# Context projections placed between the items of the token projections, and query and key parts stored once

### Which function is being tuned?

```python
x = x + L0_xattn(layernorm(x), ctx)       # causal self-attention + attention to ctx, summed, @ Wp + bp
x = x + L0_ffn(layernorm(x))              # 8 experts, the best 2, gated
x = x + L1_xattn(layernorm(x), ctx, ctx)  # attention to ctx alone
x = block_forward(x)                      # causal self-attention with rope, then 8 experts with a capacity

# in both layers with a context:
kc, vc = ctx @ Wck + bck, ctx @ Wcv + bcv           # (16, 1601, 128)
attc = einsum('bhqd,bhkd->bhqk', qc, kc) / sqrt(8)
y    = einsum('bhqk,bhkd->bhqd', softmax(attc), vc)
```

### What was edited?

It has two halves. In a and c, the context's work (`ctx_*`) loses its stage, its loops become plain calls for each sequence, and the list `c.order` puts sequence n of the context ("X") between the projections' items ("P"): two ahead of all, one after every second transpose item, one after every third product. It takes PSUM banks 4 to 7, the projections 0 to 3; its buffers move to arenaA, to free parts of arenaB and into kst. The rows of ones in kst (padding for the maximum rows) can't be set ahead any more, and come from kss by two transfers at the start of the attention. The other half: the projections store three parts instead of six terms, and the attention loads each of a query's six terms by a transfer of its own (8 rows x 2 heads x 256) and the self-attention's keys by three transfers (24, 16 and 8 rows). In a quad of part a that makes 36 loads of keys and queries where there were 12, in c 18 for 8, in d 18 for 4.

```diff
+RUNS_K = ((0, 3), (3, 2), (5, 1))
...
-        qs_d = scratch("qs_d", [H, ROWS, TOK], BF16)
-        ks_d = scratch("ks_d", [H, ROWS, TOK], BF16)
+        qs_d = scratch("qs_d", [H, 3, D, TOK], BF16)
+        ks_d = scratch("ks_d", [H, 3, D, TOK], BF16)
...
+            nbanks = 4 if c.cross else 8
...
         def proj_pe(pe, c):
-            for i, o in enumerate(c.items):
+            for what, i in c.order:
+                if what == "X":
+                    ctx_pe(pe, c, i)
+                    continue
+                o = c.items[i]
...
         def proj_act(act, c):
+                if what == "X":
+                    while pending:
+                        middle(pending.pop(0))
+                    ctx_act(act, c, i)
+                    continue
...
         def proj_sp(sp, c):
                     sp.wait_ge(c.pj.low, o.q + 1)
-                    dst, terms = c.stores[o.p]
                     buf = o.q // 2 % 3
-                    for t in range(6):
-                        sp.dma_start(dst[:, D * t:D * (t + 1), (o.ch - 1) * 512:(o.ch + 1) * 512],
-                                     q_parts[buf][:, terms[t], :]).then_inc(c.pj.stored[buf], 16)
+                    for a in range(3):
+                        sp.dma_start(c.stores[o.p][:, a, :, (o.ch - 1) * 512:(o.ch + 1) * 512],
+                                     q_parts[buf][:, a, :]).then_inc(c.pj.stored[buf], 16)
...
+        def beside(c):
+
+            order, n, took = [("X", 0), ("X", 1)], 2, 0
+            for i, o in enumerate(c.items):
+                order.append(("P", i))
+                took += o.kind != "T"
+                if n < B and (o.ch % 2 if o.kind == "T" else took % 3 == 0):
+                    order.append(("X", n))
+                    n += 1
+            return order + [("X", k) for k in range(n, B)]
...
+        def ctx_sp(sp, c, i):
+            s, r, n = c.cx, i % 2, B * c.turn + i
+            if i + 2 < B:
+                sp.wait_ge(s.filled, 8 * n + 8)
+                ctx_load(sp, c, i + 2)
+            sp.wait_ge(s.low, 4 * n + 4)
+            for p in range(3):
+                sp.dma_start(kx_d[i, :, p], k_parts[r][:, p, :]).then_inc(s.stored[r], 16)
+            sp.wait_ge(s.vout, 4 * n + 4)
+            full = (KT - 1) * P
+            sp.dma_start(vx_d[i, 0:full].rearrange("(t p) c -> p t c", p=P), v_st[r][:, 0:KT - 1, :]).then_inc(s.stored[r], 16)
+            sp.dma_start(vx_d[i, full:TC], v_st[r][0:KLAST, KT - 1, :]).then_inc(s.stored[r], 16)
...
-            if c.cross:
-                for tile in (kst, kss)[0:c.ns]:
-                    for e in range(2):
-                        put(pool.memset(tile[64 * e + 32:64 * e + 64, :, :, :], 1.0))
+            if c.name == "a":
+                for e in range(2):
+                    put(pool.memset(kss[64 * e + 32:64 * e + 64, :, :, :], 1.0))
...
             def quad_loads(b, g):
+                    def keys(dst, parts):
+                        for t, n in RUNS_K:
+                            sp.dma_start(dst[r0 + D * t:r0 + D * (t + n), g, :, :],
+                                         parts[heads(g, e), 0:n].rearrange("h p d n -> (p d) h n")).then_inc(q, 16)
+
+                    def queries(dst, parts):
+                        for t, a in enumerate(TERMS_Q):
+                            sp.dma_start(dst[r0 + D * t:r0 + D * (t + 1), g, :, :],
+                                         parts[heads(g, e), a, :, col].rearrange("h d n -> d h n")).then_inc(q, 16)
+
                     if c.cross:
-                        kx = kx_d[b]
-                        for t, n in ((0, 3), (3, 2), (5, 1)):
-                            sp.dma_start(kst[r0 + D * t:r0 + D * (t + n), g, :, :],
-                                         kx[heads(g, e), 0:n].rearrange("h p d n -> (p d) h n")).then_inc(q, 16)
-                        sp.dma_start(qst[r0:r0 + ROWS, g, :, :],
-                                     qx_d[heads(g, e), :, col].rearrange("h r n -> r h n")).then_inc(q, 16)
+                        keys(kst, kx_d[b])
+                        queries(qst, qx_d)
                     if c.self_:
-                        sp.dma_start(qss[r0:r0 + ROWS, g, :, :],
-                                     qs_d[heads(g, e), :, col].rearrange("h r n -> r h n")).then_inc(q, 16)
-                        sp.dma_start(kss[r0:r0 + ROWS, g, :, :],
-                                     ks_d[heads(g, e), :, col].rearrange("h r n -> r h n")).then_inc(q, 16)
+                        queries(qss, qs_d)
+                        keys(kss, ks_d[:, :, :, col])
...
+            if c.cross:
+                one_row = kss[:, :, :, :].rearrange("p g j n -> p (g j n)")[:, 0:TC]
+                for e in range(2):
+                    sp.dma_start(kflat[64 * e + ROWS:64 * e + ROWSM, :].rearrange("p (g n) -> p g n", n=TC),
+                                 one_row[64 * e + 52:64 * e + 55, :].unsqueeze(1).to_broadcast([3, 2 * QUADS, TC])).then_inc(ones_in, 16)
```

More of the change, by code:

```diff
@@ L59 @@
 TERMS_Q = (0, 0, 0, 1, 1, 2)
-TERMS_K = (0, 1, 2, 0, 1, 0)
+RUNS_K = ((0, 3), (3, 2), (5, 1))
 ROWS = 6 * D
@@ L157, in build @@
         q_t2 = arenaB[:, 12288:12800]
[L158 to L162, removed]
+        cx = [arenaA[:, TC * i:TC * (i + 1)] for i in range(2)]
+        k_parts = [arenaA[:, 3202 + 2402 * i:3202 + 2402 * (i + 1)].bitcast(BF16)[:, 0:3 * TC].rearrange(
             "p (a n) -> p a n", a=3) for i in range(2)]
[L164 to L167, removed]
+        k_res = [arenaB[:, 10752 + SC * i:10752 + SC * (i + 1)] for i in range(4)]
+        v_st = [kflat[:, 2 * KT * C * i:2 * KT * C * (i + 1)].bitcast(F32).rearrange("p (t c) -> p t c", t=KT) for i in range(2)]
         kx_d = scratch("kx_d", [B, H, 3, D, TC], BF16)
         vx_d = scratch("vx_d", [B, TC, C], F32)
-        qx_d = scratch("qx_d", [H, ROWS, TOK], BF16)
-        qs_d = scratch("qs_d", [H, ROWS, TOK], BF16)
-        ks_d = scratch("ks_d", [H, ROWS, TOK], BF16)
+        qx_d = scratch("qx_d", [H, 3, D, TOK], BF16)
+        qs_d = scratch("qs_d", [H, 3, D, TOK], BF16)
+        ks_d = scratch("ks_d", [H, 3, D, TOK], BF16)
         res_d = scratch("res_d", [P, TILES, C], F32)
@@ L184, in build @@
         phase_done = sem("phase_done")
+        ones_in = sem("ones_in")
         loaded = sem("loaded")
@@ L275, in proj_plan @@
                     bank += 1
-                banks = [(bank + k) % 8 for k in range(n)]
+                banks = [(bank + k) % nbanks for k in range(n)]
                 bank += n
@@ L376, in low @@
                                   ALU.subtract).then_inc(c.pj.low, 1)
-            for i, o in enumerate(c.items):
+            if c.cross:
+                ctx_ones(dve, c)
+            for what, i in c.order:
+                if what == "X":
+                    while pending:
+                        low(pending.pop(0))
+                    ctx_dve(dve, c, i)
+                    continue
+                o = c.items[i]
                 if o.kind == "T":
@@ L429, in proj_sp @@
             n = 0
-            for o in c.items:
+            for what, i in c.order:
+                if what == "X":
+                    ctx_sp(sp, c, i)
+                    continue
+                o = c.items[i]
                 if o.kind in "QR" and o.q % 2:
                     sp.wait_ge(c.pj.low, o.q + 1)
-                    dst, terms = c.stores[o.p]
                     buf = o.q // 2 % 3
-                    for t in range(6):
-                        sp.dma_start(dst[:, D * t:D * (t + 1), (o.ch - 1) * 512:(o.ch + 1) * 512],
-                                     q_parts[buf][:, terms[t], :]).then_inc(c.pj.stored[buf], 16)
+                    for a in range(3):
+                        sp.dma_start(c.stores[o.p][:, a, :, (o.ch - 1) * 512:(o.ch + 1) * 512],
+                                     q_parts[buf][:, a, :]).then_inc(c.pj.stored[buf], 16)
                     n = o.q // 2 + 1
@@ L440, in proj_sp @@
                 if n > i:
-                    sp.wait_ge(c.pj.stored[i], 96 * ((n - i + 2) // 3))
+                    sp.wait_ge(c.pj.stored[i], 48 * ((n - i + 2) // 3))
+            if c.cross:
+                for r in range(2):
+                    sp.wait_ge(c.cx.stored[r], 80 * (B // 2) * (1 + c.turn))
         def stores_wait(eng, c, o):
             if o.q >= 6 and o.q % 2 == 0:
-                eng.wait_ge(c.pj.stored[o.q // 2 % 3], 96 * (o.q // 6))
+                eng.wait_ge(c.pj.stored[o.q // 2 % 3], 48 * (o.q // 6))
         def q_part(o, a):
@@ L462, in ctx_sems @@
             return r
[L464 to L520, removed]
@@ L522, in ctx_dve, with ctx_pe @@
-        def ctx_dve(dve, c):
+        def beside(c):
[7 more added lines that the diff above has]
+            return order + [("X", k) for k in range(n, B)]
+        def ctx_pe(pe, c, i):
+            s, r, n = c.cx, i % 2, B * c.turn + i
+            if i == 0:
+                pe.wait_ge(s.one, 4 * (1 + c.turn))
+                pe.wait_ge(loaded, c.loaded)
```

(83 more changed lines are left out.)

### What did one profiled run look like?

One profiled execution on the slowest core, in us unless ns is written; L12 is line 12 of the kernel. 1 busy time (PEld: TensorE's weight loads), 2 busy tenths in 40 slices (PEclk: granted clock), 3 DMA queues, 4 the chain that ended last, 5 costly groups with the idle time before them and its releaser, 6 DMA issues. The chain is left out here.

```text
span 4143.8 us, 93113 instructions
## 1 busy us (share of the span) xinstructions
PE 3314.1 (80%) x35884; PEld 1685.0 (41%) x35884; DVE 3085.4 (74%) x4633; ACT 2633.3 (64%) x5178; POOL 787.9 (19%) x1763
## 2 busy tenths in 40 slices
PE   4659999999999997099365989999999975888247
PEld 2433443444344444088243333333333322555246
DVE  7458998999899994166745979899999968555424
ACT  3538887888778886066253878888888872444135
POOL 4001111111111110634400000000000000444354
PEclk9879999999999997599687999999999987999578
DMA  4882444444444421121187253332333214111213
GB/s 145 270 218 47 75 75 74 74 74 79 73 74 76 71 54 67 42 56 47 51 273 196 51 93 63 79 58 54 58 53 58 53 36 136 42 42 36 81 27 98
DMA packets 364509, 344.95 MB, mean 83 GB/s; under 512 B 38376, under 2 KB 301479, under 8 KB 363192
## 3 DMA queue, kind: packets, MB, share of 16 engines
q1 hardware_dynamic: 355000, 326.93, 35.2%
q0 software_dynamic: 9088, 12.28, 0.9%
HBM read 192.02 MB, written 152.49 MB: 83 GB/s over the span
## 5 line engine op out<-in xcount | busy, mean ns | idle before, releaser
L868 ACT ACTIVATE arenaA<-psum 128x512 f32<-128x512 f32 (+2 forms) x3840 | 2031.7, 580 | 606.1 <-PE psum L771 406.4
L892 DVE TENSOR_REDUCE mp<-psum 128x2 f32<-128x802 f32 x2048 | 1968.0, 992 | 208.3 <-PE psum L723 160.1
L723 PE MATMUL psum<-kst,arenaA 48*128 48x401 bf16 x4096 | 1015.6, 346 | 136.2 <-DVE mp L892 75.1
L771 PE MATMUL psum<-arenaA,kst 51*128 51x256 bf16 (+1 forms) x6656 | 1072.1, 275 | 21.3 <-DMA arenaA<-mrow 19.7
L812 PE MATMUL psum<-arenaA,arenaB 128*32 128x256 f32 x13312 | 1071.1, 394 | 2.4 <-ACT osb L876 2.3
L771 PEld LDWEIGHTS psum<-arenaA,kst 51*128 51x128 bf16 (+1 forms) x6656 | 405.3, 97 | 659.6 <-ACT arenaA L868 550.8
L723 PEld LDWEIGHTS psum<-kst,arenaA 48*128 48x128 bf16 x4096 | 311.1, 94 | 338.3 <-DVE mp L892 228.5
L812 PEld LDWEIGHTS psum<-arenaA,arenaB 128*32 128x32 f32 x13312 | 262.9, 108 | 340.0 <-issue 173.5
L1042 POOL TENSOR_SCALAR_AFFINE_SELECT arenaA<-arenaA 128x512 f32<-128x512 f32 x256 | 162.3, 635 | 870.8 <-ACT arenaA L868 847.3
L896 DVE TENSOR_REDUCE mps<-psum 128x6 f32<-128x768 f32 x256 | 245.4, 959 | 102.5 <-PE psum L734 99.7
L1030 POOL CAST mpt<-mx 128x16 bf16<-128x16 f32 (+1 forms) x128 | 25.0, 195 | 1131.1 <-DVE mx L909 928.0
(11 more groups left out here) (219 smaller groups left out, 4123.9 us busy)
## 6 DMA issues: line engine op xcount, KB each, us to landing
kx_d<-arenaB SPq DMA_DIRECT2D x96, 400.2 KB
kst<-kx_d SPq DMA_DIRECT2D x256, 150.1 KB
kst<-kx_d SPq DMA_DIRECT2D x256, 100.1 KB
vx_d<-arenaB SPq DMA_DIRECT2D x32, 768.0 KB
arenaB<-vx_d SPq DMA_DIRECT2D x32, 768.0 KB
xb_d<-fill SPq DMA_DIRECT2D x10, 1716.0 KB, 13.0
arenaB<-in_ctxT SPq DMA_DIRECT2D x32, 400.2 KB, 5.3
kst<-kx_d SPq DMA_DIRECT2D x256, 50.0 KB
```

The costliest lines, as they stand in the source:

```text
L723: return pe.matmul(psum[:, bank, 0:SC], qst[rows, g, hp, qt * P:(qt + 1) * P], kst[rows, g, hp, k0:k0 + SC], start=True, stop=True)
L771: last = pe.matmul(ps[:, hp, :], kst[rows, g, hp, t * P:t * P + m], qst[rows, g, hp, :], start=True, stop=True)
L868: act.activation(p_ring[0:m, grp % 4, 2 * e:2 * e + 2, 0:n], psum[0:m, t_bank(c, q, u, e), 0:2 * n].rearrange("p (j q) -> p j q", j=2), AC ...
L892: dve.tensor_reduce(mp[:, par, qt, hp:hp + 3:2, quarter], psum[:, bk:bk + 2, 0:SC], AX.X, ALU.max, negate=True).then_inc(s.s_free, 1)
```

### What were the times without the change?

| what | value |
|---|---|
| PE, DVE, ACT, POOL busy, share of the span | 80%, 74%, 64%, 19% |
| DMA packets, bytes | 364509, 344.95 MB, mean 83 GB/s |
| part a: first transposes of the projections, first context product | 41.8, 131.4 us |
| part a: first key load of the attention, last score product over the context | 266.0 us, 1609.3 us |
| part c: first and last context product, first key load, last score product | 2096.3, 2213.9, 2230.7, 3387.8 us |
| part d: first and last load of kss | 3513.2, 3813.8 us |
| all waits of PE (L771) for the maximum rows, parts a and c | 40.3 us in 8 |
| stores of qs_d, ks_d, qx_d | 48 of 256.0 KB each, 0.60 to 0.69 us to issue, 3.4 to 3.7 us to landing |
| context, parts a and c together | kx_d 96 stores of 400.2 KB, vx_d 32 of 768.0 and 32 of 32.5 KB, ctxT 32 loads of 400.2 KB |
| loads of kst (3 forms), qx_d, qs_d, ks_d | 256 of each, 0.3 to 0.43 us to issue (median) |

### What happened to the run time?

The kernel now needs 3.0% more time.

The changed kernel took 4295.51 us (median of four runs, 4293.38 to 4315.0) against 4174.77 us for the kernel before (4157.33 to 4188.97): a ratio of 1.0302, 95% interval 1.0245 to 1.0358, so slower. The medians differ by 120.7 us, since the profiled execution of the kernel before (4145.87 us) was faster than its median.

What follows compares the result with a forecast made beforehand. The prediction took full DMA engines to bound context and projections, and load issuing to pace d and delay a's mask rows. Minus 115 plus 190, with slack absorbing some, gave about plus 60: 4245 us, 8 times in 10 within 4110 to 4370.

Steps and rivals of the forecast that it cites:

- The context and the projections merged: Stages ahead of the attentions: transfers started earlier and fewer stored bytes save 55 us in a, 55 in c, 5 in d.
- The attention of a: Issuing takes 16.3 of 20 us a quad and nearly fits; plus 60 for stalls, plus 15 for the fuller queue elsewhere.
- the first quads of all stages: Start of the stages: the first quads were given plus 15 us.
- ten stalls of 6 us: Attention of a: behind a 13.0 us fill or waiting value load, mask rows come 8.3 us later, stalling about ten quads; plus 60.
- a fuller queue elsewhere: Attention of a, away from the quads stalled by late mask rows: the fuller issuing queue costs plus 15 us.
- The attention of d: Eighteen loads at 0.37 us need 6.7 us against a 4.5 us quad, so the issuing queue sets the pace; plus 100.
- the slack: Attention of d: room taken off the 1.5 to 2 us added to each of 64 quads, leaving plus 100 us.
- The attention of c: Part c: 18 loads in 17.5 us, so nothing is lost.
- The strongest way to the other side: 8-row loads issue at 0.30 us, fills and mask rows keep slack, d loses only 40, overlap is worth 140: 4100 us.

### Why was the prediction right or wrong?

The forecast was slower, 4245 us within 4110 to 4370. It was slower, by 3.0% (4295.51 us against 4174.77), and the time lies 50 us above the forecast. The main cause of the loss is that the attention has to issue 36, 18 and 18 loads for a quad of a, c and d where it issued 12, 8 and 4: with this half of the change alone, the context in its own stage, the kernel took 4362.92 us in a single run against 4156.93 before, and the changed kernel with only the queries stored and loaded whole again took 4096.0, 1.4% faster than before.

**The context and the projections merged were forecast to save 115 us; they saved 92.** For a the forecast was 55 and 54.3 came, for c 55 and 37.1, for d 5 and 1.0. The mechanism was right: before, the DMA engines were full in the context's stage and in the projections' stores of a, but had a share of 0.37 where these projections started and of 0.69 where the context's stage took over; merged, they are full from 80 us on at 295 to 319 GB/s. The size was wrong in c. The forecast put the same 55 us on both, though the projections' stores fall by 9.4 MB in a and by only 3.1 MB in c. A kernel with the new placing and the six stores of before tells the two apart: the placing alone gained 25.2 us ahead of a and 27.1 ahead of c, the smaller stores another 29.1 and 10.0. The memsets of kst, 10.76 us each, probably were part of the gain: in the kernel before, DVE's smallest operation of the normalisation took 9.51 and 8.40 us beside them in c, and 0.17 us without them. No run takes away the memsets alone.

**The attention of a was forecast to lose about 90 us (15 of them for the first quads of all stages together); it lost 105.2.** The step was that twelve loads in 5 us become 36 in 13.3 of a period of 20, which nearly fits, except where a fill of 13 us stands between the loads and the maximum rows: ten stalls of 6 us. The trace shows ten stalls of 4.7 to 9.3 us, 69.9 us together. With the same fill cut into 52 small transfers PE's waits for these rows fell to 8.8 us and the stage became 64.3 us shorter. Behind a large fill the queue also issued slowly, the four loads of maximum rows in 7.28 us in place of 2.94; the forecast counted only the 8.3 us that the added loads take. What it left out is the clock: in such a stall TensorE's granted clock fell (0.71 in the six microseconds from 1060 us, in which PE did nothing, 0.50 in the next six, 1.00 from 1080 on), in the mean of the stage it was 0.93 against 0.97, and PE was busy 30.2 us longer for the same products. Longer waits for the maximum rows (66.8 us), the longer busy time (30.2) and the later start of the first quad (6.9) make up 103.9 of the 105.2 us. So the 15 us for a fuller queue elsewhere were not there, and that the forecast came near is partly luck.

The Trainium skill, TensorE: Matmul & The Clock Gate, Part 1 (The HAM clock gate), says that the clock gate is set by how busy TensorE has recently been, and that an idle stretch brings it to the lower level. Here the trace agrees: 0.71 over the 6 us in which PE did nothing, and 0.50, the level of 1.2 GHz, right behind them.

**The attention of d was forecast to lose 100 us; it lost 124.1.** The step was that 18 issues at 0.37 us take longer than a quad (before 315.5 / 64 = 4.9 us, read as 4.5 from two neighbouring starts), so that SP's issuing sets the pace, at 6.7 us a quad less some slack. The mechanism was right: SP waited for PE 8.7 us in the stage instead of 165.8, PE waited for the loads of keys in 27 places instead of one, and a quad took 6.9 us. The mis-sized term is the slack: 1.5 to 2 us a quad make 96 to 128 us, of which the forecast kept 100, but the queue had almost no room left (8.7 us). The pitch measured 0.35 us, and in between single issues took up to 1.35 us. Two runs support it. With 14 idle transfers for each quad added to the kernel before, its loads unchanged, d's attention took 732.3 us, 11.4 a quad for 10.85 of issuing. With the queries whole (8 issues) it took 353.4.

What the forecast did not have at all is that d's clock fell from 0.97 to 0.67. At the lower level PE alone needs about as long for a quad as the queue does: 394 products in 43 us at 0.50, with 3909 products to 64 quads, are 6.5 quads, or 6.7 us each. So the queue and the low clock hold the stage at nearly the same pace, and relieving one of them may not be enough. A higher clock alone could have given back only about the 8.7 us that the queue still waited; this is worked out from the waits, no run shows it. With six of the 18 issues moved to ACT the queue had 124.7 us of waits, and the stage still took 422.6 us in a single run at a clock of 0.69; but there ACT's exponentials stood behind its own issues, and PE waited 38.6 us for the loads that ACT issued. Whether the low clock is only a result of the waits, and what the stage would lose to the queue with the clock kept up, stays open. That taking away the queries' issues takes away at least 86 of them (439.6 to 353.4) is measured.

The Trainium skill, DMA: Bandwidth & Descriptors, section "Issuing engines are not separate DMA queues", says that issuing from several engines at once "will only save the time on the sequencer it takes to initiate the DMA, which is usually small relative to the DMA itself". Here that time was not small: 6.3 of the 6.9 us of a quad of d. And spreading it did save SP's time, as the section says, but put 2.0 to 3.3 us a quad on ACT.

**The attention of c was forecast to lose nothing; it lost 10.7 us**, 6.7 of them in longer waits for the maximum rows (22.8 against 16.1 us) and 4 at the start of the stage. (The 40.3 us in 8 waits given for the kernel before count TensorE's weight loads too; its products alone waited 19.7 us in 4, 16.1 of them in c.)

**The sum.** The forecast added minus 115 and plus 190, took off 15 for slack and came to 60. Measured in the two traces it is minus 92 and plus 240, and 1.8 in the rest; nothing was absorbed. The steps that were off are the size of c's saving, the slack in d and the missing term for the clock in a. The strongest way to the other side that was given, 4100 us, needed loads of 8 rows to be issued in 0.30 us, which held, and fills and maximum rows to keep their slack and d to lose only 40, which did not.

### What carries over to other kernels?

A small transfer costs the queue nearly as much as one six times its size (0.30 us for 8 rows, 0.30 to 0.43 for 48): count issues times their measured pitch against the period of the loop that they feed, before trading bytes for transfers. Look at the waits of the issuing queue: 166 us of waits in 316 us of a stage was all the room there was, and what stands behind a long transfer in the same queue is late by everything put ahead of it. Where two changes come together, test each half alone: here one was worth 1.0%, the other cost 5% in a single run, and putting back one part of it, the queries' loads, took the whole loss away.

### What did the runs show of the hardware?

- An issue of 8 rows x 2 heads x 512 bytes took 0.30 us (median), of 48 rows x 2 heads 0.30 to 0.43, of 512 bytes from device memory to device memory 0.59. The number of rows hardly mattered. Why the last kind took longer, no run shows.
- What was issued right behind a fill of 1.7 MB took longer to issue: four loads of maximum rows 7.28 us in place of 2.94, two transfers of values 5.72 and 5.51 us in place of 0.38 and 0.71. Behind fills of 330 KB four loads took 2.94 us again.
- TensorE's clock can stay at its lower level in a stage that also runs at the upper one, with PE busy 42.81 of 43 us by the trace. In the profiled execution of the kernel with the queries whole it was 0.50 in one such stretch and 1.00 in another that began 42 us after its end, with the same code. The Trainium skill, TensorE: Matmul & The Clock Gate, Part 1 (The HAM clock gate), says that activity releases the throttle. This stretch doesn't agree, as long as the modelled busy time of PE is taken for its activity. No run says what let it rise.
